# Score tiles of an attention and mixture-of-experts block filled in pairs instead of singly, on one core

## The chip, the cores and the metric

One core of one Trainium2 chip runs the whole kernel. The metric is the device time of one execution in microseconds; runs are compared by their medians.

## What is computed

For 32 sequences of 512 tokens with 256 features, one transformer block (norms without weights):

```
a = layernorm(x);  q, k, v = a Wq', a Wk', a Wv' (+ biases); 16 heads of 16, rotary positions on q and k
attn = softmax(q k' / 4) v;  x1 = x + layernorm(attn Wo' + bo)
c = layernorm(x1);  shared = (silu(c sw1) * (c sw3)) sw2
s = sigmoid(c router');  the 2 best of 8 experts by s + bias, gates = s / (sum of the two)
y = shared + sum over experts of gate * (gelu(c ew1[e]) ew2[e]);  out = x1 + layernorm(y)
```

## The kernel before

The kernel runs one step per sequence and overlaps four stages of neighbouring sequences in it: stage a (norm, Q and K with rotary positions) works on the next sequence, b (attention) on the present one, c (output projection, norms, router, first expert layers) on the one before, d (second expert layers, last norm, store) on the one before that. `LOOP` is set so that no step is a hardware loop: all are written out. The 30 steps of sequence 2 to 31 hold all four stages; that of sequence 0 has no c and d, that of sequence 1 no d.

A step has two halves. In the first half the softmax maxima are found: 32 score tiles, each 128 query rows by 512 keys for two heads, are filled by TensorE (`scores`, L406 to L419, matmul at L417) and reduced by VectorE (`maxima`, L965 to L978, reduction at L977). In the second half the scores are computed again, transposed (L433), passed through exp by ScalarE (L617) and multiplied with V (L446). The maxima reach the second half as two extra rows of the operand: VectorE splits them (item MC), TensorE transposes them (MT), a DMA puts them into qS (L325).

Between the score tiles stand other items, by the tuple `FIRST_HALF`. The digit string `SCORES_AT` (L71) has one digit for each of its items: so many score tiles are filled right before this item. All engines walk the same list, and each runs its part of an item in that order: TensorE the fills and matmuls, VectorE the reductions at the same places. An engine's queue is in order, so what waits at its head holds up all behind it.

The items that matter: OT3 transposes attention output back, AT0 and AT1 transpose the attention's result, WO0 and WO1 project it, LNO1 and LNO2 are its layer norm (statistics on VectorE at L741 to L748, power on GpSimd, applying on ScalarE, adding x on GpSimd), LNC1 and LNC2 the next norm, XT0 and XT1 transpose its result, RT is the router; D2 to D15 are the second expert layers (12 matmuls of 256 columns; emptied by VectorE at L890 or, for odd ones from D3 on, by ScalarE and GpSimd), U0 to U15 and S0 to S7 the first layers (6 matmuls of 512 columns; U emptied by ScalarE), LNF1 and LNF2 the last norm, LNA1 that of the next sequence. Transposes are matmuls of L403, most others of L371 (helper `three`).

PSUM has 8 banks. Score tiles take two banks each and so have two buffers, `pair(n)`, used in turn: the fill of tile n waits for the reduction of tile n - 2 (`scores_max`; for tiles 0 and 1 for exps of the step before). One bank is for the products with V. The other three go round among the other items, in order: each item takes the bank of the third item before it, once that is emptied (`claim`). So AT1 takes the bank of D2, D7 that of WO1, D9 that of D6, D13 that of D10, U1 that of RT.

Of the kernel before, what the change touches and what calls it, by code (L numbers as in the profile page):

```python
# [67 lines left out]
           7: ["GATE"], 8: ["Q1"], 9: ["Q2"], 10: ["OT1"], 11: ["D0"], 12: ["Q3"], 14: ["OT2"], 15: ["D1"]}  # L68
EARLY = ("DS0", "DS1", "D0", "D1")

SCORES_AT = "1110011100100100000101011010011012121111211120000000000"  # L71


def stage_of(item):
# [24 lines left out]
def first_half():  # L99

    done = 0
    for n, item in enumerate(FIRST_HALF):
        upto = done + int(SCORES_AT[n])
        yield range(done, upto), item
# [940 lines left out]
```

## Time and profile before

| | us |
|---|---|
| median of 3 runs (lowest, highest) | 3847.5 (3846.4, 3847.8) |
| the profiled execution | 3846.3 |
| its span, first to last instruction | 3844.2 |
| TensorE busy | 3654.8 (95%) |
| VectorE busy | 2893.4 (75%) |
| ScalarE busy | 2318.2 (60%) |
| GpSimd busy | 1338.8 (35%) |
| mean granted clock of TensorE | 0.987 of full speed |

The page gives busy times of the whole span; a step is read in the views by time. In a view in order of time each row has its start, its length, the engine, the line of the code and the operation, the count of instructions merged, and in brackets the idle time ahead of it with what ended it. A matmul's length covers its way through the array, so neighbouring matmuls overlap in the rows: what a matmul costs TensorE is read from one start to the next. Engines are called PE (TensorE), PEld (its weight loads), DVE (VectorE), ACT (ScalarE), POOL (GpSimd) and SP (the queue that issues DMAs).

### The profile page before, as it was taken

Reading aid. Unit: us, or ns where it says so; the run is one execution under the profiler, and the core shown is the slowest. Engines: PE = TensorE matmul, PEld = TensorE weight load, DVE = VectorE, ACT = ScalarE, POOL = GpSimd, SP = SyncE. Lnnn points to the kernel's source line nnn. Section 1 sums busy time; section 2 is a strip of 40 time slices with the busy share of each in tenths; the row PEclk is TensorE's granted clock in tenths of the full one; section 3 lists DMA queues with packets and bytes.
Section 4 is the critical chain, followed back from the end, with each engine's and each line's share of the span. In section 5 each row is a group of like instructions: output and inputs, shape, how many; then the busy total and the mean of one; then the engine's idle time right before and its main releaser. Section 6 shows DMA issues by size and latency. Waiting matters only on the chain.

```text
span 3844.2 us, 65016 instructions
## 1 busy us (share of the span) xinstructions
PE 3654.8 (95%) x24704; PEld 1744.3 (45%) x24704; DVE 2893.4 (75%) x5995; ACT 2318.2 (60%) x3528; POOL 1338.8 (35%) x1288
## 2 busy tenths in 40 slices
PE   3899999999999999999999999999999999999997
PEld 0244454444444444444444444444544444444445
DVE  7677778777778777788777787777787777787753
ACT  1566656656656656666666556666566566566664
POOL 1222444323443323443223443224443234433235
PEclk6899999999999999999999999999999999999999
DMA  3011000111010111010110010110001110101100
GB/s 109 27 34 40 26 31 27 36 40 40 21 36 23 40 40 33 24 40 23 40 40 28 29 40 23 40 40 26 32 27 35 40 40 22 36 23 40 34 18 17
DMA packets 83959, 130.39 MB, mean 34 GB/s; under 512 B 15808, under 2 KB 66112, under 8 KB 83648
## 3 DMA queue, kind: packets, MB, share of 16 engines
q1 hardware_dynamic: 82640, 119.41, 9.7%
q10 hardware_dynamic: 1008, 6.82, 0.5%
q8 instruction: 196, 3.21, 0.3%
q14 instruction: 115, 0.94, 0.1%
HBM read 41.24 MB, written 16.78 MB: 15 GB/s over the span
## 4 chain that ended last, share of the span: by engine, by line
PE 69%; DVE 10%; ACT 9%; POOL 5%; issue 3%; SPq 2%; DMA 2%; POOLq 0%; DVEq 0%; ACTq 0%
PE psum L371 43%; PE psum L446 10%; PE psum L417 6%; PE psum L433 6%; ACT probs L617 6%; DVE negm L977 4%; PE psum L403 4%; POOL x L697 2%; ACT tok L553 2%; POOL rstd L690 2%; SPq L325 2%; DVE st L741 2%; DMA qS<-mrows 2%; DVE tok L869 1%; DVE cT_l L851 1%
## 5 line engine op out<-in xcount | busy, mean ns | idle before, releaser
L977 DVE TENSOR_REDUCE negm<-psum 128x2 f32<-128x1024 f32 x1024 | 1224.1, 1219 | 135.3 <-PE psum L417 133.6
L617 ACT ACTIVATE probs<-psum 128x1024 f32<-128x1024 f32 x1024 | 984.7, 1025 | 206.5 <-PE psum L433 206.0
L708 POOL TENSOR_TENSOR y<-y,oT 128x512 f32<-128x512 f32 x224 | 284.0, 1268 | 1872.6 <-ACT oT L585 1868.2
L712 POOL TENSOR_TENSOR eh_l<-rope,eh_h 128x512 f16<-128x512 f32 x512 | 587.3, 1155 | 201.0 <-ACT eh_h L597 191.6
L371 PE MATMUL psum<-cT_h,w_hi 128*128 128x512 f16 x1536 | 588.3, 383 | 2.3 <-ACT eh_h L597 2.3
L371 PE MATMUL psum<-cT_l,w_hi 128*128 128x512 f16 x1536 | 582.7, 379 | 0.0
L371 PE MATMUL psum<-cT_h,w_lo 128*128 128x512 f16 x1536 | 582.7, 379 | 0.0
L371 PE MATMUL psum<-w_hi,eh_h 128*128 128x256 f16 x2048 | 561.2, 274 | 7.6 <-DVE y L890 7.6
L371 PE MATMUL psum<-w_hi,eh_l 128*128 128x256 f16 x2048 | 558.2, 273 | 0.0
L371 PE MATMUL psum<-w_lo,eh_h 128*128 128x256 f16 x2048 | 558.2, 273 | 0.0
L446 PE MATMUL psum<-probs,vaug 128*32 128x512 f32 x4096 | 545.5, 605 | 10.9 <-DVE vaug L859 9.9
L585 ACT ACTIVATE oT<-psum,comb 128x256 f32<-128x256 f32 x448 | 187.3, 469 | 535.3 <-PE psum L371 535.2
L596 ACT ACTIVATE rope<-psum 128x512 f32<-128x512 f32 x512 | 304.9, 596 | 245.1 <-PE psum L371 182.9
L417 PE MATMUL psum<-kS,qS 48*128 48x512 f16 x2048 | 388.4, 394 | 47.0 <-DVE negm L977 34.1
L433 PE MATMUL psum<-qS,kS 50*128 50x512 f16 x2048 | 342.1, 384 | 59.7 <-ACT probs L617 25.9
L890 DVE SCALAR_TENSOR_TENSOR y<-psum,comb,y 128x256 f32<-128x256 f32 x576 | 250.2, 475 | 93.5 <-PE psum L371 91.1
L597 ACT ACTIVATE eh_h<-psum 128x512 f16<-128x512 f32 x512 | 303.0, 592 | 0.0
L371 PEld LDWEIGHTS psum<-cT_h,w_hi 128*128 128x128 f16 x1536 | 149.2, 97 | 256.4 <-issue 131.4
L371 PEld LDWEIGHTS psum<-w_hi,eh_h 128*128 128x128 f16 x2048 | 199.5, 97 | 135.6 <-issue 92.5
L417 PEld LDWEIGHTS psum<-kS,qS 48*128 48x128 f16 x2048 | 91.0, 93 | 367.8 <-issue 201.8
L371 PEld LDWEIGHTS psum<-cT_h,w_lo 128*128 128x128 f16 x1536 | 150.4, 98 | 181.9 <-issue 0.8
L433 PEld LDWEIGHTS psum<-qS,kS 50*128 50x128 f16 x2048 | 74.3, 93 | 328.4 <-ACT probs L617 214.4
(119 smaller groups left out, 5225.9 us busy)
## 6 DMA issues: line engine op xcount, KB each, us to landing
xin<-x_dram SPq DMA_DIRECT2D x32, 512.0 KB, 3.4
qS<-rot_h SPq DMA_DIRECT2D x256, 64.0 KB, 2.4
kS<-rot_h SPq DMA_DIRECT2D x256, 64.0 KB, 2.5
x<-x_dram SPq DMA_DIRECT2D x32, 512.0 KB, 3.2
x1old<-x SPq DMA_DIRECT2D x32, 512.0 KB, 3.6
out_dram<-y SPq DMA_DIRECT2D x32, 512.0 KB, 2.8
qS<-rot_l SPq DMA_DIRECT2D x128, 64.0 KB, 2.4
kS<-rot_l SPq DMA_DIRECT2D x128, 64.0 KB, 2.4
```

The source lines that it names most:

```text
L371: last = mm(dst, a, b, start=(k == 0), stop=(k == n - 1))
L417: last = mm(pair(n)[:, u * L:(u + 1) * L], qS[rows_of, j, qt * P:(qt + 1) * P], kS[rows_of, j, :], start=True, stop=True)
L433: last = mm(pair(m)[:, u * L:(u + 1) * L], kS[rows_of, 2 * g + p, kt * P:(kt + 1) * P], qS[rows_of, 2 * g + p, :], start=True, stop=True)
L446: last = mm(pv[32 * j:32 * j + 32, :], vaug[:, kt, 4 * g + j, :], probs[:, n % 2, j, :], start=(kt == 0), stop=(kt == 3))
L585: last = A(oT[:, k % 2, u * D:(u + 1) * D], src[:, u * D:(u + 1) * D], ACT.Identity, scale=comb[:, 2 + u, k + 1:k + 2])
L596: A(hid[:, n % 2, :], src, ACT.Gelu, scale=1.0 / WS)
L597: A(eh_h[:, n, :], src, ACT.Gelu, scale=1.0 / WS).then_inc(emptied[s.bank(item)], 1)
L617: A(probs[:, n % 2, 2 * p:2 * p + 2, :].rearrange("p a b -> p (a b)"), pair(m), ACT.Exp, scale=SM).then_inc(exp_done, 1)
L708: TT(half, half, oT[:, k % 2, :], ALU.add).then_inc(y_added, 1)
L712: TT(eh_l[:, n, :], hid[:, n % 2, :], eh_h[:, n, :], ALU.subtract).then_inc(h_lo, 1)
L890: last = V.scalar_tensor_tensor(y[:, t, :], src[:, u * D:(u + 1) * D], comb[:, t, e:e + 1], y[:, t, :], ALU.mult, ALU.add)
L977: V.tensor_reduce(negm[:, qt, :, j], pair(n).rearrange("p (a b) -> p a b", b=L), axis=AX.X, op=ALU.max, negate=True).then_inc(scores_max, 1)
```

## The change

Only the string `SCORES_AT` changes. The 32 tiles, their order, all other items and all waits in the code stay. Tiles that stood singly are held back until the next one and filled right behind each other, two at a time; tiles 16 and 17, 30 and 31 were pairs before at the same places.

```diff
-SCORES_AT = "1110011100100100000101011010011012121111211120000000000"
+SCORES_AT = "0200020200000200000002002000020022022020220220000000000"
```

By item, the tiles that are filled right before it (and reduced by VectorE right before its own part of it):

```
item    before   after        item    before   after
OT3     0        -            U2      13       12, 13
D2      1        0, 1         LNF2    14       -
D3      2        -            U4      15       14, 15
D4      3        2, 3         U5      16, 17   16, 17
WO0     4        -            U6      18       -
WO1     5        4, 5         U7      19, 20   18, 19
D6      6        -            U8      21       20, 21
D8      7        6, 7         U9      22       -
LNC2    8        -            U10     23       22, 23
XT0     9        8, 9         U11     24       -
D14     10       -            U12     25, 26   24, 25
RT      11       10, 11       U13     27       26, 27
U0      12       -            U14     28       -
                              U15     29       28, 29
                              S0      30, 31   30, 31
```

LNF2 and LNC2 have no work on TensorE: tiles 14 and 8 are filled there ahead of the next item that has, U3 and D13.

## Rows read from the trace of the kernel before

**Rows 1.** The page: parts 1, 4 and 5 (busy us, share, count; group with mean ns)

```profile
PE 3654.8 (95%) x24704; PEld 1744.3 (45%) x24704; DVE 2893.4 (75%) x5995; ACT 2318.2 (60%) x3528; POOL 1338.8 (35%) x1288
...
PE 69%; DVE 10%; ACT 9%; POOL 5%; issue 3%; SPq 2%; DMA 2%; POOLq 0%; DVEq 0%; ACTq 0%
...
L977 DVE TENSOR_REDUCE negm<-psum 128x2 f32<-128x1024 f32 x1024 | 1224.1, 1219 | 135.3 <-PE psum L417 133.6
...
L417 PE MATMUL psum<-kS,qS 48*128 48x512 f16 x2048 | 388.4, 394 | 47.0 <-DVE negm L977 34.1
```

**Rows 2.** Stretches: length, busy PE (count), PEld, DVE, ACT, POOL; PEclk, DMA share, GB/s

```profile
133.20:249.80 116.60, 100.92 (x612) 39.69 (x608) 83.39 (x165) 66.30 (x95) 29.45 (x30) 0.91 0.09 28
...
1532.85:1649.50 116.65, 113.53 (x776) 54.24 (x772) 89.87 (x187) 72.00 (x110) 41.56 (x40) 1.00 0.11 33
```

**Rows 3.** TensorE's waits over the 30 full steps (total us, times, longest)

```profile
PE psum L433 <- ACT probs L617: 23.9, 64, 0.5
PE psum L433 <- DMA qS<-mrows: 18.1, 30, 0.9
...
PE psum L371 <- DVE y L890: 7.1, 30, 0.2
```

**Rows 4.** TensorE in order of time (start us, us, ...), 1533.6 to 1591.3

```profile
1533.63 0.66 PE L403 MATMUL psum<-ident,oT 128*128 128x128 f32 x4 [0.40 <-ACT oT L629]
...
1537.61 1.04 PE L403 MATMUL psum<-ident,tok 128*128 128x128 f32 x8
...
1557.60 1.42 PE L403 MATMUL psum<-ident,tok 128*128 128x128 f32 x8
1558.96 0.39 PE L417 MATMUL psum<-kS,qS 48*128 48x512 f16 x2
1559.28 0.28 PE L371 MATMUL psum<-w_hi,eh_h 128*128 128x256 f16 x1
...
1591.27 0.39 PE L371 MATMUL psum<-cT_h,w_hi 128*128 128x512 f16 x1
```

**Rows 5.** The same view, 1568.9 to 1575.4: visits to the scores

```profile
1568.99 0.38 PE L371 MATMUL psum<-cT_h,w_lo 128*128 128x512 f16 x1
1569.30 0.39 PE L417 MATMUL psum<-kS,qS 48*128 48x512 f16 x2
1569.62 0.39 PE L371 MATMUL psum<-cT_h,w_hi 128*128 128x512 f16 x1
...
1570.71 0.38 PE L371 MATMUL psum<-cT_h,w_lo 128*128 128x512 f16 x1
1571.02 0.60 PE L417 MATMUL psum<-kS,qS 48*128 48x512 f16 x4
1571.56 0.39 PE L371 MATMUL psum<-cT_h,w_hi 128*128 128x512 f16 x1
...
1572.96 0.39 PE L417 MATMUL psum<-kS,qS 48*128 48x512 f16 x2
...
1574.68 0.71 PE L417 MATMUL psum<-kS,qS 48*128 48x512 f16 x4
1575.33 0.39 PE L371 MATMUL psum<-cT_h,w_hi 128*128 128x512 f16 x1
```

**Rows 6.** VectorE in order of time: three reductions from 1571.46

```profile
1571.46 3.49 DVE L977 TENSOR_REDUCE negm<-psum 128x2 f32<-128x1024 f32 x3 [0.50 <-PE psum L417]
```

**Rows 7.** VectorE in order of time, 1536.9 to 1546.2

```profile
1536.96 1.22 DVE L977 TENSOR_REDUCE negm<-psum 128x2 f32<-128x1024 f32 x1
1539.23 1.29 DVE L851 TENSOR_TENSOR cT_l<-psum,cT_h 128x512 f16<-128x512 f32 x2 [1.06 <-ACT cT_h L568]
...
1546.13 1.41 DVE L741 BATCH_NORM_STATS2 st<-tok 128x6 f32<-128x256 f32 x4
```

**Rows 8.** VectorE in order of time around LNF1, 1565.2 to 1567.5

```profile
1565.22 1.41 DVE L741 BATCH_NORM_STATS2 st<-y 128x6 f32<-128x256 f32 x4
...
1567.42 3.54 DVE L977 TENSOR_REDUCE negm<-psum 128x2 f32<-128x1024 f32 x3
```

## The prediction

> **What bounds the kernel now.** First the page: TensorE is busy for 95% of the span and carries 69% of the chain that ended last, while VectorE is busy for 75%; its largest group is the 1,024 reductions of L977, one per score tile, 1.22 us each [rows 1]. Next the table by stretches. The kernel repeats one step per sequence; in the 30 steps in which all four stages run (sequence 2 to 31), a step takes 116.6 us at granted clock 1.00, like the one shown, and TensorE is idle for about 3 us of it [rows 2]. Then the waits of TensorE over those 30 steps: the two longest are for exps and for the DMA of the row maxima, and among the answer's seven rows none is a wait of L417 for L977. The score fills of before never make TensorE wait visibly [rows 3]. So a step is TensorE's instruction stream plus a few short waits, with one exception that matters here. XT0 and XT1, 8 transposes, take 1.42 us where AT0 and AT1, also 8, take 1.04 [rows 4]: XT0 waits 0.38 us, piece by piece, for the second layer norm. That is the end of a chain AT, WO, LNO, LNC, on which VectorE does most; the D items are filling for it.
>
> **What a visit to the scores costs.** A score tile is two matmuls with 48 rows each, which run side by side. Read start to start [rows 5]: the last matmul of U3 starts at 1568.99, the fill at 1569.30, the next item at 1569.62. That is 0.63 us, and 0.22 us would have passed anyway (the spacing of L371's matmuls: U5 has five of them from 1571.56 to 0.31 ahead of 1572.96), so a single fill adds 0.41. The pair at 1571.02 takes from 1570.71 to 1571.56, 0.85, so it adds 0.63. The second tile of a burst costs just 0.22, and each merge of two visits saves 0.41 + 0.41 - 0.63 = 0.19 us. The third case is a pair that had to wait: 1574.68 to 1575.33 is 0.65 where the other pair took 0.54 (1571.02 to 1571.56), 0.11 more; by the 0.32 us that a fill takes up to the next item, its second fill began at 1575.01, right after VectorE's third reduction ended at 1571.46 + 3.49 = 1574.95 [rows 5, 6].
>
> The Trainium skill says the same in general (TensorEngine Tiling (Array Packing), Key Properties): changing the tiling mode drains the TensorE. [...]
>
> **The change, part by part.** By the two strings of digits, tiles are filled in 28 visits before (24 singles, 4 pairs) and in 16 pairs after. Twelve merges at 0.19 are 2.3 us of a step. No instruction is added or removed. The tile ahead of OT3 was free, because TensorE waited 0.40 us behind it for ACT's oT, until 1533.63 [rows 4], so some 0.2 us is lost again. VectorE does its reductions at the same places of the order, so tiles held back are reduced later too. I now carry one full step, that of 1532.85 to 1649.5, through both queues with those durations.
>
> *Part A, up to D14.* Before, tile 2 is reduced at 1536.96, in a gap: VectorE then waits 1.06 us for ACT's cT_h [rows 7]. After, tiles 2 and 3 both stand behind AT1. Tiles 0 and 1 are reduced behind OT3 until 1537.31 and D2 is emptied at about 1538.1, which is when AT1 gets its bank (AT1 refills D2's), so AT1 isn't earlier than before; the cT_l pair is, by about 0.2. From cT_l on VectorE runs without a gap up to LNO1. Before, it had three reductions there (tiles 3, 4, 5), after it has four (2 to 5): + 1.13 - 0.2, so LNO1 starts 0.9 us later, at 1547.0 [rows 7]. On TensorE tile 5 waits for tile 3's reduction (0.35) and D7 for WO1's bank (0.1), all of it beside the chain. Behind LNO1 the chain is POOL, ACT, POOL, VectorE as before; its reductions of tiles 6 and 7 end before LNC1's last input, so the delay stays 0.9. D13 now waits about 0.8 for D10's bank, emptied behind LNC1, and XT1 ends at 1559.86 where it ended at 1558.96. Since tile 10 no longer stands between, D14 starts 0.6 us later than before (1559.28) [rows 4]. The merges of this part give nothing: TensorE's saved time turned into waiting for the layer norm. D9's wait of 0.24 us for D6's bank (7.1 us in 30 steps) goes away in the same stretch, with no effect [rows 3].
>
> *Part B, D14 to S0.* Before this takes 1559.28 to 1591.27, 32.0 us, with 17 visits: 13 x 0.41 + 4 x 0.63 + 0.11 = 8.0 [rows 4, 5]. After, 11 pairs: 11 x 0.63 = 6.9. Against that stand waits. A pair is filled at T; VectorE starts the first reduction at T + 0.44 (1571.02 to 1571.46), and two take 2.36 (1.13 from one to the next, 1.23 for the last), so both buffers are free at T + 2.80 and the second fill of the next pair can start at T + 2.84 [rows 5, 6]. With one U item between two pairs TensorE is there at T + 1.94 + 0.22 = T + 2.16 (1571.02 to 1572.96 is the 1.94) [rows 5]. So it waits 0.68 us. With two U items between it doesn't wait. One U item between stands in four places: tiles 14/15 to 16/17, 18/19 to 20/21, 24/25 to 26/27, 28/29 to 30/31. In the first, VectorE is late already: LNF1 waits for D15's way over ACT and POOL (+0.8 against before, since D15 is), takes 2.2 us, and tiles 12 and 13 are reduced only behind it [rows 8], to about 1570.5. Tile 15 then waits 0.75 and tile 17 another 0.33. Sum of waits: 0.75 + 0.33 + 3 x 0.68 + 0.1 (U1 for RT's bank) = 3.2. Part B is 6.9 + 3.2 - 8.0 = +2.1 us.
>
> The Trainium skill's advice to rotate matmul groups through different PSUM banks, so that the emptying of one overlaps the next group (Perfetto Trace Analysis, Matmuls), speaks against the change: a burst takes both score buffers, and the overlap is gone. The trace agrees as far as the 0.11 us wait of the pair at 1574.68 goes.
>
> *The rest of a step* (S items, MT, the DMA of the maxima, exps) keeps its order; MT stands five S items behind the last tile, and the reductions of 30 and 31 end while S0 to S1 run. I cost it at nothing; were that cover gone, it would be at most one reduction, 1.13 us.
>
> **Sum.** 0.6 + 2.1 = 2.7 us in each of 30 steps, 81 us. Step 1 has no D items; it waits for VectorE in many places already, takes 116.6 us too [rows 2], and its part B is the same; I put 2 us, bounds 0 and 3. Step 0 fills tiles one behind the other in both versions, since only score tiles stand in its first half: 0. The profiled execution took 3846.3 us (span 3844.2 and 2.1 outside) and becomes 3929; the median of the runs shown, 3847.5, becomes 3930.
>
> Unknown prices: the saving of a merge between 256-column D items (no such pair in the trace; 0 to 0.2, I take the 0.19 of [rows 5], and it hardly counts, as part A is bound by the chain). The chain's delay in part A: from -0.2 (hidden) to +1.13 (one whole reduction), I take 0.9. A wait at a close pair: 0.11 (the one seen) to 0.9, I take 0.68, since the 0.11 had a single tile ahead of it and not a pair. These bounds give about +0.3 to +3.6 a step; the outer ones are not likely together.
>
> **The rivals.**
> *The merges arrive (faster).* If the reductions kept pace, a step would lose 12 x 0.19 = 2.3 us, 31 steps 71 us: 3776. For it: VectorE idles a quarter of the time, and 0.5 us before many reductions. It decides at the close pairs: the second fill finds its buffer if 0.44 + r + (r + 0.1) + 0.04 is under 2.16, so for a reduction r below 0.79 us; it is 1.13. Against it as well: part A gives TensorE's savings to the layer norm. 7%.
> *Only part B pays.* If one more reduction ahead of LNO1 is swallowed (ACT or POOL late anyway), D14 starts 0.3 us earlier than before and a step costs 1.8 us: 3903. 10%.
> *It cancels.* Close pairs wait about 0.2 us each and part A moves nothing: within 8 us of 3847.5. 5%.
> *More than I count.* A late VectorE holds banks of U or D items too, and each such wait adds up: 3.6 us a step, 3960. 8%.
> The forecast, 3905 to 3955: 70%.
>
> **How the numbers follow.** Slower holds the forecast, part B alone and the larger case, 88%; faster 7%; the same 5% (0.2%, 8 us, is about what a measurement of this kernel tells from no change). The range runs from 3885 to 3955: it takes in part B alone and leaves out some 2 in 10.
>
> **What would show it.** In the profile after: a step of about 119.3 us; a row in TensorE's waits of L417 for L977, about 120 times or more, up to 0.8 us, some 2.5 to 3 us a step; the page's idle time ahead of L417 larger than 47 us by some 90; LNO1 0.9 us later behind cT_l; the first D14 matmul 0.6 us later, S0 2.7 us later. Wrong it would be if pairs with one U item between them show no wait, or if XT1 ends no later.

## The result and the profile after

The changed kernel takes 3934.6 us (median of 4 runs, 3934.0 to 3936.7) against 3847.4 for the kernel before (median of 4): 1.0228 times as long, 95% interval 1.0210 to 1.0246. That is 87 us more; the forecast was 83 more, 3930.

The page of the changed kernel, parts 1, 4 and 5, answers to [rows 1]:

```profile
PE 3630.3 (92%) x24704; PEld 1744.6 (44%) x24704; DVE 2875.8 (73%) x5995; ACT 2317.3 (59%) x3528; POOL 1339.8 (34%) x1288
...
PE 56%; DVE 21%; ACT 9%; POOL 6%; issue 4%; SPq 2%; DMA 2%; POOLq 0%; DVEq 0%; ACTq 0%
...
L977 DVE TENSOR_REDUCE negm<-psum 128x2 f32<-128x1024 f32 x1024 | 1190.7, 1217 | 174.7 <-PE psum L417 174.7
...
L417 PE MATMUL psum<-kS,qS 48*128 48x512 f16 x2048 | 353.3, 391 | 125.0 <-DVE negm L977 107.4
```

TensorE has the same instructions and is busy 24 us less, in a span that is 88 us longer. The largest fall is in the group of L417: 388.4 us before, 353.3 after, 35 us less. What it lost is idle time: 47.0 us ahead of that group before, 125.0 after, 107.4 of it ended by L977. And the chain that ended last ran through VectorE for 10% of the span before and 21% after; L977 alone has 14% of it.

TensorE's waits over the full steps (total us, times, longest us), to be held against [rows 3]:

```profile
PE psum L417 <- DVE negm L977: 68.9, 146, 0.6
PE psum L433 <- ACT probs L617: 21.8, 58, 0.5
PE psum L403 <- ACT oT L629: 21.5, 30, 0.7
PE psum L371 <- DVE y L890: 19.4, 29, 0.9
```

The row that did not exist before is now the longest: L417 waits for L977, 68.9 us over 29 of the 30 full steps, 2.4 us in each, five times a step: at tile 5 (0.2 us), at tile 15 and at the second fill of three close pairs (a sixth wait, at tile 17, is too short for a row). The wait of L371 for L890 (a bank of a D item) has another place: the 7.1 us of before were D9's, which is gone, and the 19.4 us are D13's, which waits for D10's bank.

How long a step is, from OT3 to OT3 (TensorE in order of time; first the kernel before, OT3 of sequence 2 and of sequence 31, then the changed one, the same two and the one whose step is read below):

```profile
253.84 0.66 PE L403 MATMUL psum<-ident,oT 128*128 128x128 f32 x4 [0.40 <-ACT oT L629]
```

```profile
3627.56 0.66 PE L403 MATMUL psum<-ident,oT 128*128 128x128 f32 x4 [0.40 <-ACT oT L629]
```

```profile
254.74 0.66 PE L403 MATMUL psum<-ident,oT 128*128 128x128 f32 x4 [0.72 <-ACT oT L629]
```

```profile
1567.02 0.66 PE L403 MATMUL psum<-ident,oT 128*128 128x128 f32 x4 [0.72 <-ACT oT L629]
```

```profile
3713.98 0.66 PE L403 MATMUL psum<-ident,oT 128*128 128x128 f32 x4 [0.72 <-ACT oT L629]
```

(3627.56 - 253.84) / 29 is 116.34 us before, (3713.98 - 254.74) / 29 is 119.28 after: 2.9 us a step. (Two of the 29 steps before and four after are 0.3 us longer than the others; the step read below is one of them in either kernel.) Now where in the step. All times below are behind the start of its OT3, which is 1533.63 before [rows 4] and 1567.02 after. VectorE after, in order of time:

```profile
1572.41 1.29 DVE L851 TENSOR_TENSOR cT_l<-psum,cT_h 128x512 f16<-128x512 f32 x2 [0.93 <-ACT cT_h L568]
1573.62 2.35 DVE L977 TENSOR_REDUCE negm<-psum 128x2 f32<-128x1024 f32 x2
...
1580.44 1.41 DVE L741 BATCH_NORM_STATS2 st<-tok 128x6 f32<-128x256 f32 x4
...
1593.98 1.28 DVE L851 TENSOR_TENSOR cT_l<-psum,cT_h 128x512 f16<-128x512 f32 x2
...
1599.56 1.40 DVE L741 BATCH_NORM_STATS2 st<-y 128x6 f32<-128x256 f32 x4 [1.12 <-POOL y L708]
...
1601.75 6.91 DVE L977 TENSOR_REDUCE negm<-psum 128x2 f32<-128x1024 f32 x6
```

LNO1 starts 13.42 behind OT3, where it started 12.50 [rows 7]: 0.92 us later, with four reductions between cT_l and it (the row at 1573.62 has two of them). TensorE after, the end of the first part and the second part:

```profile
1589.86 0.28 PE L371 MATMUL psum<-w_hi,eh_h 128*128 128x256 f16 x1 [0.65 <-DVE y L890]
...
1593.28 0.28 PE L371 MATMUL psum<-w_hi,eh_h 128*128 128x256 f16 x1
...
1594.70 0.60 PE L417 MATMUL psum<-kS,qS 48*128 48x512 f16 x4
1595.36 0.17 PE L500 MATMUL psum<-w_router,cT_h 128*128 128x16 f16 x1
```

```profile
1603.13 0.39 PE L417 MATMUL psum<-kS,qS 48*128 48x512 f16 x2
1604.16 0.39 PE L417 MATMUL psum<-kS,qS 48*128 48x512 f16 x2 [0.64 <-DVE negm L977]
...
1609.44 0.60 PE L417 MATMUL psum<-kS,qS 48*128 48x512 f16 x4
...
1611.38 0.39 PE L417 MATMUL psum<-kS,qS 48*128 48x512 f16 x2
1612.28 0.39 PE L417 MATMUL psum<-kS,qS 48*128 48x512 f16 x2 [0.52 <-DVE negm L977]
```

```profile
1627.24 0.39 PE L417 MATMUL psum<-kS,qS 48*128 48x512 f16 x2 [0.52 <-DVE negm L977]
1627.56 0.39 PE L371 MATMUL psum<-cT_h,w_hi 128*128 128x512 f16 x1
```

D14 starts 26.26 behind OT3 (25.65 before), +0.61. S0 starts 60.54 behind it (57.64 before), so the second part grew by 2.29. The pair at 1609.44 and its close neighbour show the mechanism in three rows: first fill of the neighbour at 1611.38, second at 1612.28, which is 2.84 us behind 1609.44. Without a wait it would have come 0.22 us after 1611.38, at 1611.60; it waited 0.68 (the row says 0.52, since it counts only the time in which no matmul was under way).

### The profile page after: what moved, and what is told of

The parts are those of the page before. It is cut to its first block, busy times and chain, and to the rows that moved or that the text cites. A ratio compares the mean times of both kernels' runs of the same rounds, so it can differ in the third digit from the quotient of the medians.

```text
span 3931.9 us, 65016 instructions
## 1 busy us (share of the span) xinstructions
PE 3630.3 (92%) x24704; PEld 1744.6 (44%) x24704; DVE 2875.8 (73%) x5995; ACT 2317.3 (59%) x3528; POOL 1339.8 (34%) x1288
## 4 chain that ended last, share of the span: by engine, by line
PE 56%; DVE 21%; ACT 9%; POOL 6%; issue 4%; SPq 2%; DMA 2%; POOLq 0%; DVEq 0%; ACTq 0%
PE psum L371 33%; DVE negm L977 14%; PE psum L446 10%; PE psum L433 6%; ACT probs L617 6%; PE psum L403 3%; PE psum L417 3%; DVE st L741 3%; POOL x L697 2%; ACT tok L553 2%; POOL rstd L690 2%; SPq L325 2%; DMA qS<-mrows 2%; DVE tok L869 1%; POOL y L708 1%
## 5 line engine op out<-in xcount | busy, mean ns | idle before, releaser
L977 DVE TENSOR_REDUCE negm<-psum 128x2 f32<-128x1024 f32 x1024 | 1190.7, 1217 | 174.7 <-PE psum L417 174.7
L371 PE MATMUL psum<-cT_h,w_hi 128*128 128x512 f16 x1536 | 586.7, 382 | 2.3 <-ACT eh_h L597 2.3
L371 PE MATMUL psum<-cT_l,w_hi 128*128 128x512 f16 x1536 | 582.7, 379 | 0.0
L371 PE MATMUL psum<-cT_h,w_lo 128*128 128x512 f16 x1536 | 582.7, 379 | 0.0
L371 PE MATMUL psum<-w_hi,eh_h 128*128 128x256 f16 x2048 | 560.9, 274 | 20.6 <-DVE y L890 20.5
L371 PE MATMUL psum<-w_hi,eh_l 128*128 128x256 f16 x2048 | 558.2, 273 | 0.0
L371 PE MATMUL psum<-w_lo,eh_h 128*128 128x256 f16 x2048 | 558.2, 273 | 0.0
L417 PE MATMUL psum<-kS,qS 48*128 48x512 f16 x2048 | 353.3, 391 | 125.0 <-DVE negm L977 107.4
L890 DVE SCALAR_TENSOR_TENSOR y<-psum,comb,y 128x256 f32<-128x256 f32 x576 | 250.4, 476 | 90.5 <-PE psum L371 87.1
L371 PEld LDWEIGHTS psum<-w_hi,eh_h 128*128 128x128 f16 x2048 | 199.5, 97 | 159.3 <-issue 90.2
L371 PEld LDWEIGHTS psum<-cT_h,w_hi 128*128 128x128 f16 x1536 | 149.5, 97 | 255.4 <-issue 101.6
L417 PEld LDWEIGHTS psum<-kS,qS 48*128 48x128 f16 x2048 | 74.4, 94 | 364.3 <-DVE negm L977 245.7
L371 PEld LDWEIGHTS psum<-cT_h,w_lo 128*128 128x128 f16 x1536 | 150.4, 98 | 181.9 <-issue 0.8
```

Of the source, the lines that this page charges most:

```text
L371: last = mm(dst, a, b, start=(k == 0), stop=(k == n - 1))
L417: last = mm(pair(n)[:, u * L:(u + 1) * L], qS[rows_of, j, qt * P:(qt + 1) * P], kS[rows_of, j, :], start=True, stop=True)
L890: last = V.scalar_tensor_tensor(y[:, t, :], src[:, u * D:(u + 1) * D], comb[:, t, e:e + 1], y[:, t, :], ALU.mult, ALU.add)
L977: V.tensor_reduce(negm[:, qt, :, j], pair(n).rearrange("p (a b) -> p a b", b=L), axis=AX.X, op=ALU.max, negate=True).then_inc(scores_max, 1)
```

## The experiments

Every run was timed beside the kernel before, whose medians were 3846.5 to 3847.2 us; ratios are to that kernel, with their 95% intervals. "Step" is again OT3 to OT3: 116.31 us for most steps of the kernel before, 119.24 for the changed one. Where a diff shows `SCORES_AT`, this string is the only change.

### The first part alone

```diff
-SCORES_AT = "1110011100100100000101011010011012121111211120000000000"
+SCORES_AT = "0200020200000200000002011010011012121111211120000000000"
```

> The change alone for tiles 0 to 9 (items OT3 to XT1); from D14 on the digits are those of before. Theory (part A waits for the layer norm, whose chain holds one more reduction; part B waits at close pairs): LNO1 starts 0.9 us later behind OT3, XT1 ends 0.9 us later, and as tile 10 is filled singly ahead of D14 again, a step is 0.9 us longer: about +27 us, 3874. Rival (all of the loss comes from pairs that stand close together, and the first part gains by its merges): 4 merges less at 0.19 us, 3820 to 3847.

Measured: 3875.6 us, 1.0074 (1.0057 to 1.0091), +29 us; a step 117.26, +0.95. TensorE waits for L977 in it only 0.2 us a step, so the loss of this part is not the score buffers. VectorE in order of time (OT3 of this step starts at 1311.15):

```profile
1316.54 1.29 DVE L851 TENSOR_TENSOR cT_l<-psum,cT_h 128x512 f16<-128x512 f32 x2 [0.93 <-ACT cT_h L568]
...
1324.56 1.41 DVE L741 BATCH_NORM_STATS2 st<-tok 128x6 f32<-128x256 f32 x4
```

LNO1 is 13.41 behind OT3, as in the changed kernel, though no tile from 10 on was moved. The rival, a gain by the merges, falls.

### The second part alone

```diff
-SCORES_AT = "1110011100100100000101011010011012121111211120000000000"
+SCORES_AT = "1110011100100100000101002000020022022020220220000000000"
```

> The change alone for tiles 10 to 31 (items D14 to S0); tiles 0 to 9 are filled as before. Theory: XT1 ends as before, D14 starts 0.3 us earlier, then part B costs 2.3 us: a step is 2.0 us longer, about +60 us, 3907, with three waits of 0.5 to 0.7 us of L417 for L977 at the close pairs and one at tiles 14/15 behind LNF1. Rival (the loss is carried over from a VectorE that is late out of the first part, so the second part alone keeps pace): no waits of L417 over 0.2 us at 14 to 17, and under +35 us.

Measured: 3905.3 us, 1.0152 (1.0136 to 1.0169), +59 us; a step 118.20, +1.9. TensorE's waits over the full steps:

```profile
PE psum L417 <- DVE negm L977: 65.2, 118, 0.7
...
PE psum L371 <- DVE y L890: 7.2, 30, 0.2
```

2.2 us a step of waits for L977, with a first part that is as before. The rival, that VectorE comes late out of the first part, falls. The two halves, +29 and +59, sum to 88 us, and the whole change costs 87: they hardly depend on each other.

### Half the reduction

The deciding number of the forecast was the length of a reduction: under 0.79 us the second fill finds its buffer. So in both kernels the reduction was cut to half the keys. These two kernels leave out the other half, so their maxima are not those of the softmax; they serve for the time alone.

```diff
-                V.tensor_reduce(negm[:, qt, :, j], pair(n).rearrange("p (a b) -> p a b", b=L), axis=AX.X,
+                V.tensor_reduce(negm[:, qt, :, j], pair(n).rearrange("p (a b) -> p a b", b=L)[:, :, 0:L // 2], axis=AX.X,
```

> The kernel before with each reduction over the first 256 of its 512 keys for each head (so the maxima are of half the keys): VectorE's reduction falls from 1.13 to an estimated 0.6 us start to start. It serves as the base for the next run. Theory: the first part's chain loses three half reductions, and TensorE's arrival at XT0 then sets the time: 0.4 to 0.6 us a step less, 3828 to 3836. Rival (VectorE as a whole is the bound): 32 x 0.5 us a step less, far below 3400.

> The changed kernel with the same halved reductions (maxima of half the keys). Theory: with a reduction r of about 0.6 us, below the 0.79 us at which the second fill finds its buffer (0.44 + 2r + 0.1 + 0.04 against 2.16), the waits at the close pairs are gone and the merges arrive: against the kernel before with halved reductions it is faster, by 0.5 to 1.8 us a step, 15 to 55 us. Rival (bursts cost something of their own, by banks held or by the order of the other items, and not by the reductions' length): not faster than its base, or slower by 20 us and more.

Measured: 3814.3 us with the old string (0.9915, 0.9899 to 0.9932), 3762.6 us with the new one (0.9781, 0.9764 to 0.9797). Their ratio is 3762.6 / 3814.3 = 0.986: the same 12 merges that cost 87 us now gain 52. L977 in the page of each (first the old string, then the new one), and the waits of the second:

```profile
L977 DVE TENSOR_REDUCE negm<-psum 128x2 f32<-128x512 f32 x1024 | 689.7, 688 | 433.2 <-PE psum L417 432.0
```

```profile
L977 DVE TENSOR_REDUCE negm<-psum 128x2 f32<-128x512 f32 x1024 | 658.8, 685 | 366.5 <-PE psum L417 365.3
```

```profile
PE psum L433 <- ACT probs L617: 23.9, 64, 0.5
PE psum L403 <- ACT oT L629: 21.6, 30, 0.7
```

A reduction's row is 0.69 us long, about 0.60 from one to the next (a full one has 1.22 and 1.13), and no wait of L417 for L977 is left among the waits of the full steps. A step goes from 115.84 to 114.09 us, 1.75 less, of the 2.3 that twelve times 0.19 would be. What is missing lies ahead of D14: XT1 ends 24.63 us behind OT3 with the new string and 25.01 with the old one, only 0.38 less, since XT0 waits for the layer norm in both. Two rivals fall: that bursts cost something of their own, and, by the 3814.3 us of the old string (under 3400 was its number), that VectorE as a whole is the bound. The old string's own gain was underrated (3828 to 3836 expected): its full steps gave 0.47 us each, as forecast, but OT3 of sequence 1 starts at 123.9 and not at 138.7 us, because the step of sequence 0 has next to nothing but reductions in its first half.

### One close pair

```diff
-SCORES_AT = "1110011100100100000101011010011012121111211120000000000"
+SCORES_AT = "1110011100100100000101011010011012022111211120000000000"
```

> The kernel before with one close pair of the change alone: tile 18 from U6 to U7 and 20 from U7 to U8, so that 18, 19 and 20, 21 are pairs with one U item between them; 28 visits become 27. Theory (a second fill waits until 2.84 us after the first fill of the pair ahead): one merge saves 0.19 us, the new wait of 0.68 takes the place of one of 0.11: +0.4 us a step, 3858, and a row of some 30 waits of L417 for L977 of 0.5 us. Rival (a single close pair is evened out by VectorE's idle 0.5 us around it, and only many of them build up): -0.2 to 0 us a step, 3841 to 3847.

Measured: 3859.0 us, 1.0030 (1.0019 to 1.0041), +12 us; a step 116.68, +0.37. Its TensorE in order of time:

```profile
1345.70 0.60 PE L417 MATMUL psum<-kS,qS 48*128 48x512 f16 x4
...
1347.64 0.39 PE L417 MATMUL psum<-kS,qS 48*128 48x512 f16 x2
1348.54 0.39 PE L417 MATMUL psum<-kS,qS 48*128 48x512 f16 x2 [0.52 <-DVE negm L977]
```

Again 2.84 us from the first fill of the pair to the second of its neighbour. The forecast was 3858; the rival, that VectorE's idle time evens out a single close pair, falls. One close pair is a loss by itself; it needs no build-up.

### One reduction out of the norm's chain

The edit is to the changed kernel:

```diff
-SCORES_AT = "0200020200000200000002002000020022022020220220000000000"
+SCORES_AT = "0210010200000200000002002000020022022020220220000000000"
```

> The changed kernel with tile 2 back at its old place ahead of D3 and tile 3 alone ahead of D4 (tiles 0, 1 still a pair at D2, 4, 5 at WO1, all else as changed). So between cT_l and LNO1 VectorE has three reductions again and not four, and TensorE has one visit more. Theory (one reduction more in the norm's chain is what part A costs): LNO1 starts 0.8 to 1.0 us earlier behind OT3 than in the changed kernel, a step is 0.7 to 1.0 us shorter in spite of the visit, 3934 less 21 to 30: about 3909. Rival (part A's loss is D13 waiting for D10's bank or other banks, and the number of reductions ahead of LNO1 isn't what counts): one visit more, +0.2 us a step, 3940.

Measured: 3917.9 us, 1.0183 (1.0166 to 1.0200), 17 us less than the changed kernel, where 21 to 30 were expected; a step 118.60, 0.64 less. (Step 1 took 119.2 us here and 116.3 in the changed kernel, which takes 3 us from the gain; the cause of that stays open.) OT3 of the step shown starts at 1325.69:

```profile
1331.56 1.29 DVE L851 TENSOR_TENSOR cT_l<-psum,cT_h 128x512 f16<-128x512 f32 x2 [0.28 <-ACT cT_h L568]
...
1338.45 1.41 DVE L741 BATCH_NORM_STATS2 st<-tok 128x6 f32<-128x256 f32 x4
```

LNO1 is 12.76 behind OT3, 0.66 less and not 0.8 to 1.0: the visit at D3 and the third reduction ahead of cT_l made cT_l start at 5.87 where it stood at 5.39. With one visit more the kernel is faster, so the rival falls: the count of visits isn't what the first part pays for, and one reduction fewer between cT_l and LNO1 is worth most of its 0.9 us.

### Versions drawn from this

Then pairs were put where they should not lengthen the chain. Six strings against the kernel before, in the order in which they follow: the pair at OT3, five merges, tiles 5 and 6 at D7, tile 7 at D9, tile 7 at D11, and that with 3 and 4 at WO0.

```diff
-SCORES_AT = "1110011100100100000101011010011012121111211120000000000"
+SCORES_AT = "2010011100100100000101011010011012121111211120000000000"
+SCORES_AT = "2010002100000200000002002010011012121111211120000000000"
+SCORES_AT = "2010002000020100000002002010011012121111211120000000000"
+SCORES_AT = "2010011000020001001001011010011012121111211120000000000"
+SCORES_AT = "2010011000020000010101011010011012121111211120000000000"
+SCORES_AT = "2010002000020000010101011010011012121111211120000000000"
```

> The kernel before with tile 1 moved from D2 to OT3, so that tiles 0 and 1 are a pair in the 0.4 us in which TensorE waits for ACT's oT; nothing else. Theory: a single visit of 0.41 us goes and the second fill's 0.22 us hides in the wait; AT0 comes 0.4 us earlier and the norm's chain with it: 0.3 to 0.4 us a step, 3836. Rival (VectorE then reaches OT3's product one reduction later, and AT0 waits for it): 0 to +0.5 us a step, 3847 to 3862.

Measured: 3835.4 us, 0.9967 (0.9955 to 0.9980), -12 us; a step 115.9, -0.4. AT0 starts 3.54 us behind OT3 (3.97 before) and LNO1 12.07 (12.50 before). A pair in a wait that is there anyway is free, and what it frees moves the norm's chain.

> Pairs only where they add no reduction to the norm's chain and no close neighbour: 0, 1 at OT3; 2 at D3; 3, 4 at WO0; 5 at WO1; 6, 7 at D8; 8, 9 at XT0; 10, 11 at RT; all else as before. Five merges. Theory: the chain still has three reductions between cT_l and LNO1 and sets the end of XT1, so of the merges ahead of XT0 only the first counts (0.4 us); 10, 11 add 0.2 to 0.3: 0.6 to 0.7 us a step less, 3827. Rival (merges pay wherever TensorE is busy): 5 x 0.19 + 0.2 + D9's wait 0.24 = 1.4 us a step, 3804.

Measured: 3838.1 us, 0.9977 (0.9967 to 0.9986), where 3827 was expected: four more merges than the last, and 3 us slower. As expected the chain took what the merges ahead of XT0 freed (LNO1 is 12.06 behind OT3, with the last run 12.07), but the merge of 10, 11 gave nothing either. Its VectorE (OT3 at 1299.90) shows why:

```profile
1311.96 1.41 DVE L741 BATCH_NORM_STATS2 st<-tok 128x6 f32<-128x256 f32 x4
...
1323.23 2.36 DVE L977 TENSOR_REDUCE negm<-psum 128x2 f32<-128x1024 f32 x2 [0.93 <-PE psum L417]
1325.50 1.28 DVE L851 TENSOR_TENSOR cT_l<-psum,cT_h 128x512 f16<-128x512 f32 x2
```

Tiles 8 and 9 are reduced straight ahead of XT's cT_l and hold it to 25.60 behind OT3; RT waits for that, by 0.11 us. One wait for a reduction came as well: tile 5 behind the pair 3, 4 (10.7 us in the 30 steps), beside the chain, as LNO1 shows.

> As the run with five merges, but tile 5 leaves the chain: 5, 6 are a pair at D7, behind LNO1, and 7 stands at D8 alone. Theory: with two reductions and not three between cT_l and LNO1 the chain ends 1.1 us earlier than there, so TensorE's own work sets the arrival at XT0 and the merges ahead of it pay: 0.5 to 0.9 us a step less than the five merges, 3800 to 3812. Rival (the chain isn't what holds XT0 once some merges are in; or VectorE is late at LNC1 instead): the same as the five merges, 3827.

Measured: 3848.3 us, 1.0004 (0.9995 to 1.0014). This one missed, also the rival's number. TensorE's waits and VectorE's statistics (OT3 at 1302.68):

```profile
PE psum L417 <- DVE negm L977: 31.2, 30, 1.0
...
PE psum L500 <- DVE cT_l L851: 18.2, 30, 0.6
```

```profile
1313.61 1.41 DVE L741 BATCH_NORM_STATS2 st<-tok 128x6 f32<-128x256 f32 x4
...
1316.40 3.48 DVE L977 TENSOR_REDUCE negm<-psum 128x2 f32<-128x1024 f32 x3
...
1320.58 1.48 DVE L741 BATCH_NORM_STATS2 st<-x 128x6 f32<-128x256 f32 x4
```

LNO1 did come 1.1 us earlier (10.93 behind OT3, 12.06 in the run above), but tiles 5, 6 and 7, 3.5 us of VectorE in one go, then stood ahead of LNC1, which starts 17.90 behind OT3 in both. TensorE had no chain to wait for and waited for the reductions instead: 1.0 us for tile 7's buffer and 0.6 at RT.

> Drawn from the runs so far: 0, 1 at OT3; 2 at D3; 3 at D4; 4 at WO0; 5, 6 as a pair at D7 (behind LNO1); 7 at D9 (behind LNC1); 8 at D12; 9 at XT0; 10 on as before. Tile 5's reduction leaves the stretch from cT_l to LNO1, tile 7's the stretch from LNO1 to LNC1, and no pair stands right ahead of XT0. Theory: both norms of the chain end 1.1 us earlier, TensorE's own work then sets the arrival at XT0, about 0.7 us a step less than with the pair at OT3 alone: 3810 to 3818. Rival (VectorE's total up to XT's cT_l decides, wherever the reductions stand, as the mix with 5, 6 at D7 and 7 at D8 suggests): no gain over the pair at OT3 alone, 3832 to 3840.

Measured: 3831.1 us, 0.9958 (0.9945 to 0.9972); a step 115.8. The forecast of 3810 to 3818 missed, and the time is nearer to the rival's 3832 to 3840, though not for the rival's reason: XT0 doesn't wait any more, so the chain was shortened, but TensorE's waits have

```profile
PE psum L371 <- DVE y L890: 20.4, 30, 0.7
```

which is D13 at D10's bank, behind tile 7's reduction, 0.68 us a step. One place further on:

> As the run with tiles 5, 6 at D7 and 7 at D9, but tile 7 goes to D11 and 8 to LNC2 (D13), so that VectorE empties D10's bank before it reduces tile 7. Theory: what was left there is the wait of D13 for D10's bank, 0.68 us a step; it goes, and TensorE's own work sets the step: 0.5 to 0.7 us a step less than there, 3810 to 3816. Rival (the norm's chain or XT's cT_l takes over at once): at most 0.2 us a step less, 3825 to 3831.

Measured: 3815.9 us, 0.9920 (0.9907 to 0.9934), -31 us; a step 115.3, 1.0 less than before. It beats both kernels: it is 119 us faster than the changed one. Among its waits none of L371 for L890 and none of L417 for L977 is left; XT0 and XT1 take 1.46 us (1.04 without a wait), so the norm's chain is again what holds them.

> The same and tiles 3, 4 as a pair at WO0, one visit less. Theory: with TensorE's own work as the bound ahead of XT0 a merge that adds no wait pays its 0.19 us in full: 6 us less than the run without it, 3804 to 3811. Rival (the bound ahead of XT0 is the chain again): no difference.

Measured: 3817.9 us, 0.9923 (0.9910 to 0.9937), no different from the run without the merge of 3, 4. The rival's number came, but not for the rival's reason. TensorE from AT0 to WO0, first without the merge, then with it:

```profile
1297.25 1.04 PE L403 MATMUL psum<-ident,tok 128*128 128x128 f32 x8
...
1298.54 0.28 PE L371 MATMUL psum<-w_hi,eh_h 128*128 128x256 f16 x1
...
1300.28 0.28 PE L371 MATMUL psum<-w_hi,cT_h 128*128 128x256 f16 x1
```

```profile
1297.62 1.04 PE L403 MATMUL psum<-ident,tok 128*128 128x128 f32 x8
1298.72 0.28 PE L371 MATMUL psum<-w_hi,eh_h 128*128 128x256 f16 x1
...
1300.67 0.28 PE L371 MATMUL psum<-w_hi,cT_h 128*128 128x256 f16 x1
```

WO0 starts 3.03 us behind AT0 without and 3.05 with the merge. Nothing waits in between: the visit that went stood behind the transposes, where it cost 0.19 (D4 starts 1.29 behind AT0 with it, 1.10 without it), and the second tile of the pair costs 0.21. This merge was worth nothing before any chain could take it. With the five merges, where 3, 4 was one of them, WO0 is 3.05 behind AT0 too.

## Why the prediction came true, and where it was off

The forecast was 3930 us, in a range of 3885 to 3955; measured were 3934.6. Both mechanisms that it named are there, and both parts have nearly its sizes. That the total is off by 5 us only is in part luck: several smaller terms were off in both directions. By its steps:

- *A merge saves 0.19 us.* This holds between matmuls of L371, where the visits in the trace after have the spacings of those before; behind transposes it saves less (last section). With halved reductions the twelve merges gained 1.75 of 2.3 us a step. The sign is that of the Trainium skill's rule that a change of tiling mode drains the TensorE (TensorEngine Tiling (Array Packing), Key Properties). The runs show what a visit costs and not a drain by itself. It was the smaller of two effects.
- *Part A, +0.6.* D14 is 0.61 later, by LNO1 0.92 later (forecast 0.9). The waits came where the step put them: AT1 for D2's bank (0.24 us in the steps' waits of L403 for L890), D13 for D10's (0.65 in its row, 0.82 by the starts, forecast 0.8), and D9's is gone. The first part alone and the run with tile 2 back show that the cause is the reductions between cT_l and LNO1.
- *Part B, +2.1.* Measured 2.29. The waits at the three close pairs with one U item between them are 0.68 each, to the hundredth; one alone costs 0.37 us a step, and they go when the reduction is short. The term that was too small is the beginning of the part. The step let RT follow tile 11 without a wait; it took 0.66 us from the pair's first fill to RT (1594.70 to 1595.36) where a free pair takes 0.54, since RT waits for XT1's cT_l (1593.98 + 1.28 = 1595.26), and the reductions of the pair 8, 9 stand ahead of it on VectorE. I had put the pair 8, 9 ahead of XT0 at no cost. LNF1 then started 32.54 behind OT3 (31.59 before), 0.95 later and not 0.8, and tile 15 waited 0.81 and not 0.75.
- *The rest of a step, nothing.* 0.61 + 2.29 = 2.90 of the 2.94 us of a step, so the order behind S0 absorbed and added next to nothing.
- *Step 1, +2.* OT3 of sequence 1 to that of sequence 2 took 115.1 us before and 116.3 after: +1.1. This was too high by 0.9 us, where the 0.2 us a step that part B lacked make 6 us in 30 steps.
- *The end, nothing.* In the profiled executions, from the last OT3 to the end of the span it is 104.7 us before and 103.0 after, with the same 612 matmuls. Before, the granted clock fell to 0.50, the lower of its two levels (1.2 and 2.4 GHz), at about 3804 us, right behind 2 us in which TensorE was busy for 0.34 only, and it started 11 matmuls in 2 us; in the same place after, the clock stayed at 1.00 and it started 21. The profiles of the experiments have either length, with strings of either kind, so these 1.7 us are not of the change; by chance they bring the difference of the two profiled executions nearer to the forecast.
- *The length of a step.* The forecast read 116.6 us from the windows of [rows 2], for the full steps and for step 1. From OT3 to OT3 most full steps take 116.3 and step 1 115.1. So its mark of 119.3 was met (119.28) by a start that was 0.3 too long and a growth that was 0.2 too small. The sum of the time uses the growth alone and isn't touched.
- *The bounds.* "+0.3 to +3.6 a step" has a slip at its low end: a delay of -0.2 in part A gives -0.5 us there, and three close pairs that wait 0.11 give 2.1 - 1.7 = +0.4 in part B, so the low end is -0.1. Neither the forecast nor its range was worked out from it.
- *The rival that the merges arrive* named 0.79 us of reduction as the point from which it wins; at 1.13 it lost, at 0.60 it won. Only these two lengths were run; the point itself wasn't.
- The marks that were to show it came, three of them smaller than forecast: 146 waits in 29 steps (120 times or more were forecast), up to 0.6 us in the row (0.8), 2.4 us a step (2.5 to 3), idle time ahead of L417 up by 78 us (90). S0 came 2.9 us later (2.7).

## What to carry to other kernels

With two buffers, filling both at once gives up the overlap between fill and emptying: the second fill of a pair needs both tiles of the pair ahead to be emptied, so it comes no sooner than one fill and two reductions behind that pair's first fill (2.84 us here), and where the producer comes round sooner it waits by the difference, while a single tile at a time did not. Before merging visits for their fixed cost, count for each place what the in-order consumer now does ahead of what: one reduction more ahead of a norm's statistics cost 0.9 us a step, a merge between other matmuls gives 0.19 at most. A burst pays most where it falls into a wait that is there anyway (0.4 us a step at OT3).

## What was not expected

A visit's price depends on its neighbours. Between matmuls of L371 a single tile adds 0.41 us, but right behind transposes 0.19 (the last pair of fences) to 0.32 (D14 behind XT1, in [rows 4]), so a merge across such a place saves next to nothing, where the forecast took 0.19 for every merge. And the place of one tile weighs a lot: tile 7 at D9 or at D11 (and tile 8 at D12 or D13) is 15 us of the whole kernel (3831.1 against 3815.9), through a single bank that VectorE empties one reduction later.
